# Graph attention layer with routed FFN on one core: node update with logits from x1 itself, division shared by ScalarE and GpSimd, and five idle matmuls in each tile

### What is the reference?

```python
# x: 6250 x 512 float32, 100000 edges; gnn() is attention over 8 heads, sums over edges
x = x + gnn(layernorm(x), src, dst, ...)      # rst = segment_sum(msg) with weights exp_e / max(denom, 1e-16)
xf = layernorm(x)
router_logits = xf @ Wr + br                  # 512 x 8
topk_logits, topk_idx = jax.lax.top_k(router_logits, 1)
gate = softmax(topk_logits, axis=1)           # of one value
for e in range(8):
    h = relu(xf @ W1[e] + b1[e])              # 512 -> 256
    oe = h @ W2[e] + b2[e]                    # 256 -> 512
    out = out + where(topk_idx == e, gate * oe, 0)
return x + out
```

### What does the change do?

Router logits are formed from x1 and no longer from its normalised rows: the tile that is transposed is x1 itself, the product with Wr is kept as it is, and afterwards, for 40 tiles at once and then for 9, the mean times the column sums of Wr is subtracted, the result is multiplied by the reciprocal standard deviation, and the bias is added. The normalisation per tile and the root per tile leave the node update. Row x1 is stored with its variance, and the FFN phase takes root and reciprocal for each of its 56 tiles. Four of the eight heads are divided on ScalarE and four on GpSimd; the denominators of two tiles are handled at once. GpSimd keeps a copy of mean and variance. TensorE runs 28 matmuls of 512 columns of zeros at the start and 5 in each tile (3 behind the transposes, 2 behind the logits), whose result nobody reads. Loads run six tiles ahead and the first two tiles are asked for before the router weights.

```diff
 def node_update_phase(nc, c, f, x, sums, x1_rows, Wr, br, W1, W2):
 
     R = 8
+    A = 4
+    ON_ACT = 4
+    EARLY = NT // R * R - R
...
         wr = sb("wr", [P, KC, NX])
...
         stats = sb("stats", [P, 2, 6])
...
+        rstd = sb("rstd", [P, NT])
+        shift = sb("shift", [P, NT, NX])
         ps_t = [ps(f"t{i}", [P, D]) for i in range(2)]
         ps_r = [ps(f"r{i}", [P, NX]) for i in range(2)]
+        ps_columns = ps("columns", [P, NX])
...
         weights_in = sem("weights_in")
         tile_in = [sem(f"tile_in{i}") for i in range(R)]
...
                 if not isinstance(i, int) or i > 0:
-                    store(i - 1, (r + 3) % 4)
...
                 load(i, i)
+            sp.dma_start(wr[:, :, :], Wr.rearrange("(k p) n -> p k n", p=P)).then_inc(weights_in, 16)
...
-            for r in range(4):
-                sp.wait_ge(row_out[r], 16 * -(-(NT - r) // 4))
...
 
         @block.vector
         def _(dve):
             link = Chain(dve, ordered)
-            dve.wait_ge(weights_in, 32)
-
-            def denominator(i, r, k):
...
-                wait(dve, averaged, i - 1)
-                link(dve.tensor_scalar(den[:, s], agg[:, r, D:SUM], 1e-16, None, ALU.max))
-                dve.reciprocal(den[:, s], den[:, s]).then_inc(den_ready, 1)
+
+            def denominators(i, r, k, n):
+
+                for a in range(n):
+                    dve.wait_ge(tile_in[r + a], 32 * (k + 1))
+                wait(dve, averaged, i + n - R)
+                wait(dve, scaled, i + n - R)
+                link(dve.tensor_scalar(den[:, r:r + n], agg[:, r:r + n, D:SUM], 1e-16, None, ALU.max))
+                dve.reciprocal(den[:, r:r + n], den[:, r:r + n]).then_inc(den_ready, n)
...
-                s = r % 2
+                s = r % A
                 dve.wait_ge(averaged, i + 1)
-                wait(dve, row_out[r % 4], 16 * turn)
-                dve.tensor_tensor(row[:, r % 4, 0:D], xt[:, r], rst[:, s], ALU.add).then_inc(added, 1)
+                dve.wait_ge(scaled, i + 1)
+                wait(dve, row_out[s], 16 * turn)
+                wait(dve, transposed, i - A + 1)
+                wait(dve, moments_kept, i - A + 1)
+                dve.tensor_tensor(row[:, s, 0:D], xt[:, r], rst[:, s], ALU.add).then_inc(added, 1)
...
-
-            def normalise(i, r):
-                s = r % 2
-                dve.wait_ge(std_ready, i + 1)
-                link(dve.reciprocal(row[:, r, D + 1:XROW], std[:, s]))
-                wait(dve, transposed, i - 1)
-                dve.tensor_scalar(xn[:, s], row[:, r, 0:D], row[:, r, D:D + 1], row[:, r, D + 1:XROW],
-                                  ALU.subtract, ALU.mult).then_inc(xn_ready, 1)
...
             def keep_routes(i, s):
                 dve.wait_ge(routed, i + 1)
-                dve.tensor_tensor(c.route[:, bass.ds(i * NX, NX)], ps_r[s][:, :], brb[:, :], ALU.add).then_inc(routes_read, 1)
...
+                dve.tensor_scalar(c.route[:, bass.ds(i * NX, NX)], ps_r[s][:, :], 1.0, None, ALU.mult).then_inc(routes_read, 1)
...
+            def normalise_routes(first, last, kept, turn):
+
+                n = last - first
+                routes = c.route[:, first * NX:last * NX].rearrange("p (t e) -> p t e", e=NX)
+                wide = [P, n, NX]
+                dve.wait_ge(rooted, turn)
+                dve.wait_ge(routes_read, kept)
+                dve.reciprocal(rstd[:, first:last], rstd[:, first:last])
+                link(dve.tensor_tensor(shift[:, first:last], moved_mean[:, first:last, 0].unsqueeze(2).broadcast_to(wide),
+                                       columns[:, :].unsqueeze(1).broadcast_to(wide), ALU.mult))
+                link(dve.tensor_tensor(routes, routes, shift[:, first:last], ALU.subtract))
+                link(dve.tensor_tensor(routes, routes, rstd[:, first:last].unsqueeze(2).broadcast_to(wide), ALU.mult))
+                link(dve.tensor_tensor(routes, routes, brb[:, :].unsqueeze(1).broadcast_to(wide), ALU.add))
...
             def step(i, r, k):
-                if exists(i + 3):
-                    denominator(i + 3, (r + 3) % R, k + (r + 3) // R)
-                if exists(i + 1):
-                    normalise(i + 1, (r + 1) % 4)
+                if r % 2 == 0 and exists(i + 4):
+                    denominators(i + 4, (r + 4) % R, k + (r + 4) // R, 2 if exists(i + 5) else 1)
+                add_mean(i, r, R // A * k + r // A)
+                if isinstance(i, int) and i == 1:
+                    dve.wait_ge(columns_summed, 1)
+                    dve.tensor_copy(columns[:, :], ps_columns[:, :])
+                if not isinstance(i, int) or i > 1:
+                    keep_routes(i - 2, r % 2)
+                if isinstance(i, int) and i == EARLY + 4:
+                    normalise_routes(0, EARLY, EARLY, 1)
...
+            keep_routes(NT - 2, (NT - 2) % 2)
+            keep_routes(NT - 1, (NT - 1) % 2)
+            normalise_routes(EARLY, NT, NT, 2)
+
+        @block.gpsimd
+        def _(pool):
+            at = ON_ACT * HD
+
+            def scale(i, r):
+
+                s = r % A
+                pool.wait_ge(den_ready, i + 1)
+                wait(pool, added, i - A + 1)
+                pool.tensor_tensor(rst[:, s, at:D].rearrange("p (h f) -> p h f", f=HD), agg[:, r, at:D].rearrange("p (h f) -> p h f", f=HD),
+                                   den[:, r, ON_ACT:H].unsqueeze(2).broadcast_to([P, H - ON_ACT, HD]), ALU.mult).then_inc(scaled, 1)
+
...
+            def step(i, r, k):
                 if exists(i + 2):
...
+                    scale(i + 2, (r + 2) % R)
+                keep_moments(i, r % A)
...
                 act.wait_ge(den_ready, i + 1)
-                wait(act, added, i - 1)
-                for h in range(H):
-                    ins = act.activation(rst[:, s, h * HD:(h + 1) * HD], agg[:, r, h * HD:(h + 1) * HD], ACT.Identity,
-                                         scale=den[:, s, h:h + 1])
+                wait(act, added, i - A + 1)
+                for h in range(ON_ACT):
+                    ins = act.activation(rst[:, r % A, h * HD:(h + 1) * HD], agg[:, r, h * HD:(h + 1) * HD], ACT.Identity,
+                                         scale=den[:, r, h:h + 1])
                 ins.then_inc(averaged, 1)
...
+            def roots(first, last):
+                act.wait_ge(moments_kept, last)
+                act.activation(rstd[:, first:last], moved_mean[:, first:last, 1], ACT.Sqrt, bias=c.eps[:, 0:1]).then_inc(rooted, 1)
...
             def step(i, r, k):
-                if exists(i + 3):
-                    average(i + 3, (r + 3) % R)
                 if exists(i + 2):
-                    root(i + 2, (r + 2) % 4)
-                if exists(i + 1):
-                    copy(i + 1, (r + 1) % 2)
+                    average(i + 2, (r + 2) % R)
+                if not isinstance(i, int) or i > 0:
+                    copy(i - 1, (r + 1) % 2)
+                if isinstance(i, int) and i == EARLY + 1:
+                    roots(0, EARLY)
 
...
+            copy(NT - 1, (NT - 1) % 2)
+            roots(EARLY, NT)
...
+            def fill(n):
+                for _ in range(n):
+                    pe.matmul(ps_idle[:, :], c.zeros_bf[:, 0:P], c.zeros_bf[:, 0:D], start=True, stop=True)
+
             def transpose(i, s):
-                pe.wait_ge(xn_ready, i + 1)
+                pe.wait_ge(added, i + 1)
                 wait(pe, copied, i - 1)
                 for k in range(KC):
-                    ins = pe.transpose(ps_t[s][:, k * P:(k + 1) * P], xn[:, s, k * P:(k + 1) * P], c.ident[:, :])
+                    ins = pe.transpose(ps_t[s % 2][:, k * P:(k + 1) * P], row[:, s, k * P:(k + 1) * P], c.ident[:, :])
                 ins.then_inc(transposed, 1)
...
+            fill(WARM)
             pe.wait_ge(weights_in, 32)
-            transpose(0, 0)
+            for k in range(KC):
+                ins = pe.matmul(ps_columns[:, :], c.ones[:, :], wr[:, k], start=k == 0, stop=k == KC - 1)
+            ins.then_inc(columns_summed, 1)
 
             def step(i, r, k):
-                if exists(i + 1):
-                    transpose(i + 1, (r + 1) % 2)
-                route(i, r % 2)
-
-            tiles(pe, None, NT, 4, step)
+                transpose(i, r % A)
+                fill(FILL - FILL // 2)
+                if not isinstance(i, int) or i > 0:
+                    route(i - 1, (r + 1) % 2)
+                fill(FILL // 2)
+
+            tiles(pe, None, NT, R, step)
+            route(NT - 1, (NT - 1) % 2)
...
             def normalise(t, r, turn):
+                dve.wait_ge(std_ready, t + 1)
                 dve.wait_ge(gathered[r], 16 * (turn + 1))
+                link(dve.reciprocal(std[:, r % 4], std[:, r % 4]))
                 wait(dve, x_turned, t - 1)
-                dve.tensor_scalar(xn[:, r % 2], rows[:, r, 0:D], rows[:, r, D:D + 1], rows[:, r, D + 1:XROW],
+                dve.tensor_scalar(xn[:, r % 2], rows[:, r, 0:D], rows[:, r, D:D + 1], std[:, r % 4],
```

(125 more changed lines are left out.)

### What did one profiled run look like?

How to read it: one execution, slowest core, us unless ns; L and a number is a source line. 1 busy time by engine, 2 the same in 40 slices (tenths; PEclk the granted TensorE clock), 3 DMA queues, 4 the chain that set the end, 5 groups by cost and what they waited for, 6 DMA issues and landing times. The chain is left out here.

```text
span 1743.7 us, 40516 instructions
## 1 busy us (share of the span) xinstructions
PE 1471.7 (84%) x8584; PEld 1201.8 (69%) x8585; DVE 1283.5 (74%) x3464; ACT 541.9 (31%) x2056; POOL 955.7 (55%) x1084
## 2 busy tenths in 40 slices
PE   4999939888888898888888879888886994899996
PEld 3888827667777676666676767766676994566664
DVE  6756568878878788878887878878857998455553
ACT  1321112222222222222322323233228994122221
POOL 1300047777777777777777777777740001444442
PEclk9999969999999899989999999999995555899998
DMA  5444358878888888888888888888859994333331
GB/s 190 150 134 133 126 168 238 237 236 242 247 248 244 242 248 247 241 250 254 255 253 254 252 252 254 268 257 258 255 161 322 339 327 168 112 123 122 120 116 41
DMA packets 136684, 374.15 MB, mean 215 GB/s; under 512 B 23344, under 2 KB 27442, under 8 KB 136204
## 3 DMA queue, kind: packets, MB, share of 16 engines
q0 software_dynamic: 75968, 250.03, 48.8%
q1 hardware_dynamic: 52316, 93.79, 15.8%
q10 hardware_dynamic: 8208, 28.58, 4.8%
HBM read 320.29 MB, written 54.70 MB: 215 GB/s over the span
## 5 line engine op out<-in xcount | busy, mean ns | idle before, releaser
L591 POOL DMA_INDIRECT msg_rows<-node_table,msg_index x832 | 794.7, 955 | 237.8 <-issue 225.3
L862 PE MATMUL msg_ps_sum<-msg_message,msg_hot 128*128 128x260 f32 x3328 | 834.1, 405 | 27.8 <-DVE msg_message L650 22.4
L862 PEld LDWEIGHTS msg_ps_sum<-msg_message,msg_hot 128*128 128x128 f32 x3328 | 646.2, 200 | 130.1 <-issue 32.1
L650 DVE TENSOR_TENSOR msg_message<-msg_rows,msg_ps_chain 128x2048 f32<-128x2048 f32 x208 | 473.1, 2274 | 0.0
L764 ACT COPY msg_stage<-logit 128x48 bf16 x832 | 190.6, 231 | 174.9 <-issue 103.5
L847 PEld LDWEIGHTS msg_ps_chain<-msg_stage,msg_hotT 128*128 128x128 bf16 x2496 | 87.2, 96 | 181.0 <-issue 137.1
L847 PE MATMUL msg_ps_chain<-msg_stage,msg_hotT 128*128 128x16 bf16 x2496 | 93.6, 170 | 131.4 <-ACT msg_stage L764 123.4
L632 DVE TENSOR_SCALAR msg_hot<-lane,step_dst 128x128 f32<-128x128 f32 x832 | 186.5, 294 | 0.0
L459 PE MATMUL prp_ps_v<-proj,prp_xT 128*128 128x264 f32 x784 | 185.7, 391 | 1.0 <-ACT prp_xT L390 1.0
L770 ACT ACTIVATE msg_ps_chain<-msg_z 128x32 f32<-128x32 f32 x208 | 41.7, 201 | 455.7 <-DVE msg_z L644 332.3
L459 PEld LDWEIGHTS prp_ps_v<-proj,prp_xT 128*128 128x128 f32 x784 | 147.6, 193 | 24.6 <-issue 1.1
(11 more groups left out here) (191 smaller groups left out, 1322.9 us busy)
## 6 DMA issues: line engine op xcount, KB each, us to landing
msg_dst_wide<-dst_rows ACTq DMA_DIRECT2D x52, 512.0 KB
msg_rows<-node_table,msg_index POOLq DMA_INDIRECT x832, 3.8
node_table<-prp_row SPq DMA_DIRECT2D x49, 260.0 KB, 2.1
sums<-msg_out SPq DMA_DIRECT2D x49, 260.0 KB, 3.9
upd_agg<-sums SPq DMA_DIRECT2D x49, 260.0 KB, 4.1
x_rows<-upd_row SPq DMA_DIRECT2D x49, 257.0 KB, 4.9
prp_xt<-in_x SPq DMA_DIRECT2D x48, 256.0 KB, 2.8
upd_xt<-in_x SPq DMA_DIRECT2D x48, 256.0 KB, 5.2
```

Source lines behind the costliest of these rows:

```text
L591: pool.indirect_dma_start(out=rows[:, r, j], out_offset=None, in_=table, in_offset=bass.IndirectOffsetOnAxis(ap=index[:, r, j:j + 1], axis ...
L650: dve.tensor_tensor(message[:, b, :, 0:D].rearrange("p g (h f) -> p g h f", h=H), rows[:, q, :, 0:D].rearrange("p g (h f) -> p g h f", h=H ...
L862: ins = pe.matmul(ps_sum[:, half * BANK:][:, bass.ds(at, SUM // 2)], hot[:, q, j], message[:, q % 2, j, half * (SUM // 2):(half + 1) * (SU ...
```

### What were the times without the change?

| what | value |
|---|---|
| time, median of 3 runs | 1748.38 us (1748.25 to 1750.87) |
| the profiled execution's own time | 1745.64 us |
| its span, first to last instruction | 1743.7 us |
| mean granted TensorE clock | 0.905 |
| busy PE, DVE, ACT, POOL over the span | 84%, 74%, 31%, 55% |
| first divide of the node update starts | 1313.53 us |
| last logits of the node update written | 1455.40 us |

### Did it help?

Slower: a run takes 1.2% more time than it did.

The changed kernel takes 1769.08 us (median of 4, 1766.49 to 1771.46) against 1749.12 us (median of 4), a ratio of 1.0124, 95% interval 1.0107 to 1.0142. It is 20 us slower; 1738 us had been forecast, in a range that ended at 1751.

What follows compares the result with a forecast made beforehand. The node update, bound by ScalarE at 2.70 us a tile, was to become limited by TensorE and DMA; 5 to 7 us from tiles, about 5 from the start, less under 1 in the FFN, gave minus 10: 1738 us, range 1726 to 1751.

Steps and rivals of the forecast that it cites:

- ScalarE sets 2.70 us a tile and is relieved by the change: Node update: ScalarE, busy 19.87 of 20 us, sets the 2.70 us period; the change leaves it about 1.6 us a tile.
- With the clock lifted, TensorE needs about 2.5 us a tile: Node update: at 2.4 GHz transposes and logits shrink to 1.4 us and idle matmuls add about 1.1, 2.5 us together.
- The new period is about 2.55 to 2.6 us, limited by TensorE and DMA: Node update: TensorE and DMA each need 2.5 us a tile; over 49 tiles the new period saves 5 to 7 us.
- 965 KB a tile: Node update: bytes a tile was taken to move, 2.5 us at 382 GB/s.
- The start saves about 5 us: Node update's start: loads go ahead of weights, and two divides and the root no longer precede the first transpose; about 5 us.
- The strongest way to the other side is that the clock stays at 0.50, at 1855 us: Node update: TensorE would need 4.9 us a tile, 49 tiles costing 110 us more; chance of any slower result 0.15.
- The FFN loses under 1 us: FFN phase, bound by TensorE: loses under 1 us at its start.
- wash: Node update's end: loses the last tile's normalisation but gains the late corrections, taken to cancel.

### Why was the prediction wrong?

The main cause of the 20 us is an order of work on VectorE that the prediction did not cost. VectorE takes the denominators of tiles i+4 and i+5 before it adds tile i, while the load of tile i+5 is issued only once tile i-3 has been added and stored, two tiles' work earlier. In the kernel before, a load had a median of 10.88 us between its issue and VectorE's asking. In the changed one it has 5.27, at the least 2.24, and the six waits for loads among tiles 10 to 47 ended 4.1 to 6.3 us after the issue. So VectorE stands still at its wait with four tiles ready in SBUF, once for 13.5 us at the start much as before and for 22 us more behind that.

Asking for the same denominators two steps later, with nothing else changed, left only the waits of the start and made the changed kernel 23 us faster (1744.0 us, 3.3 below the kernel before of its chip). Issuing the loads seven tiles ahead and not six, with the denominators as early as ever, raised the least distance from 2.24 us to 4.38 and took the kernel to 1747.2 us, level with the kernel before. Cutting the loads of the kernel before from five tiles ahead to two made it 32.6 us slower, 1780.3 us, at a median distance of 3.29 us. So the short distance is needed for the loss, and by itself it makes a kernel lose, in that last run more than here because it was shorter.

How the waits turned into time is shown by TensorE. It stood still for 12.3 us in five waits for VectorE, and behind four of them its clock was 0.50 for 7 to 16 us, so that a tile took 4.51 us and not 2.32. With the 7.5 us at 0.50 at the start, that is about 26 us of the phase, an estimate from 53 us busy at 0.50. Of the 38 us that the two make together, 17 are left as loss between the first add and the last, since the other tiles followed each other in 2.32 us and not in the 2.76 of before.

**ScalarE sets 2.70 us a tile and is relieved by the change: right.** In 80 us of the middle of the phase its busy time fell from 78.2 us to 37.1. With the order mended, at 2.44 us a tile, busy times come to about 1.46 us a tile for ScalarE, 1.06 for GpSimd and 2.03 for VectorE, against 1.6, 1.1 and 2.1 forecast.

**With the clock lifted, TensorE needs about 2.5 us a tile: right in the mechanism.** With the clock at 1.00 a tile followed the other in 2.32 us. At 0.50 it took 4.51, where 4.9 had been forecast for that case.

**The new period is about 2.55 to 2.6 us, limited by TensorE and DMA: this step failed.** It set durations of engines and a rate of bytes side by side and put the waits for loads at nothing, as if they came as early as before. That term turned the gain into a loss. The mean from the first add to the last was 149.65 / 48 = 3.12 us, against 2.76 before. The bytes were put too high as well: 965 KB a tile stands in no row, and the transfers issued in the phase come to about 923 KB (260 + 256 + 257 KB of 1024 bytes a tile, and 1024 KB of weights for every eight). The rate itself was not at fault: with later denominators the queues gave 373 GB/s and a tile took 2.44 us. The gain that had been forecast for this stretch, 5 to 7 us, is there as soon as the loads are early enough: with later denominators first to last add took 126.4 us against 132.6.

**The start saves about 5 us: wrong in sign.** The first add came 15.1 us after the last copy of the message phase, before 10.7. Two divides and a root less don't help where the first add stands behind the denominators of tiles 0 to 5, and so behind the loads of all six. Even with the later denominators the first add came 12.1 us after that copy, 11.7 without idle matmuls, so the start saves nothing either way. The timeline after shows the waits for tiles 3 and 5, and then the add:

```profile
1317.99 0.17 DVE L1024 TENSOR_SCALAR upd_den<-upd_agg 128x16 f32<-128x16 f32 x1 [2.83 <-DMA upd_xt<-in_x]
...
1320.76 0.17 DVE L1024 TENSOR_SCALAR upd_den<-upd_agg 128x16 f32<-128x16 f32 x1 [2.24 <-DMA upd_xt<-in_x]
...
1321.21 0.63 DVE L1035 TENSOR_TENSOR upd_row<-upd_xt,upd_rst 128x512 f32<-128x512 f32 x1
```

**The strongest way to the other side is that the clock stays at 0.50, at 1855 us: it did not stay there, and it is no cause by itself.** The clock was at 0.81 in the middle of the phase, and at 0.50 only behind waits in which TensorE had idled from 2.2 to 4.8 us; behind one of 1.37 us it stayed at 1.00. The Trainium skill, in "TensorE: Matmul & The Clock Gate", section "HAM oscillation — how this bites in real kernels", describes a matmul kernel whose clock falls after each wait for a load, so that the matmuls behind it start slow; the trace agrees for four of the five waits between the first add and the last, with 1.00 before a wait of 3.14 us and 0.50 behind it. The falls carry much of the loss in the changed kernel, but late loads start them, and without them the loss is as large. With no idle matmuls in the tiles and the clock at 0.50 in the middle of the phase, the same early denominators cost 19 us against the kernel before and 23 against the same kernel with later ones (1766.6 and 1743.1 us); VectorE then waited 37.6 us for loads beside the first wait. With later denominators the kernels with the matmuls and without took 1744.0 and 1743.1 us.

**The FFN loses under 1 us: undersized.** From the end of the node update to the end of the span, routing included, it is 287.7 to 287.9 us in three traces with the FFN as it was, and 288.9 to 291.1 in the five with root and reciprocal in it, 1 to 3 us more. It wasn't taken apart.

What is left of the forecast gain, 3 to 4 us with the order mended against the 10 forecast, is less than the phase's own gain: without the matmuls the mended phase took 143.0 us against 151.0, and the phases behind it took 1 to 3 of these 8 back. The end was no wash either where idle matmuls hold the clock: correcting the logits of 40 tiles in one piece kept VectorE busy for 2.6 us, TensorE idled 2.43 us, and some 16 us behind that ran at 0.50, in the trace of the kernel with later denominators. At its start TensorE stood still for 4.74 us for the bias, which was asked for behind six tiles' loads.

### What carries over to other kernels?

When a change makes an engine ask for data in larger groups or earlier in its order, work out from the issue and wait statements how many steps lie between the issue of a load and the first instruction that waits for it, multiply by the period, and hold the result against the time to landing. A ring of eight buffers and loads six tiles ahead say nothing of it: what counts is the step at which the consumer, working through its own order, first asks. The ring sets a limit too: with eight buffers no load can go out before the tile eight earlier is used. Look at the least distance and not only at the median, since here a few late loads made the long waits. Where an engine's clock falls behind a wait, count the slow stretch in its price. Ask for data behind the work that is already possible. An idle matmul that holds the clock up pays only where TensorE sets the pace, and then it must cost less than the clock gives back; here the two cancelled.

### What did the runs show of the hardware that was not expected?

- The sum of the queues was not at its limit at 349 GB/s with a DMA share of 1.02: with denominators asked for later and shorter tiles they gave 373 GB/s over 80 us, at a share of 1.05. A share near 1 did not mark the ceiling.
- Behind an idle stretch of 3.14 us the granted clock was 0.50 for some 15 us although TensorE was busy all that time, and behind one of 2.70 us for 16. Behind 2.19 and 2.94 us it was back after about 7, and behind 1.37 us it never fell.
- Five idle matmuls of 512 columns in a tile of 2.75 us held the clock at 1.00, where the same tiles without them ran at 0.50 with TensorE busy 18.9 of 20 us.
- Halving the clock and dropping the idle matmuls left the tile nearly the same in the middle of the phase, 2.51 us against 2.44.
